# First loads of an eight-core transformer kernel shared out anew between two DMA queues

**Trace summary.** The page is one execution under the profiler, slowest core; times in us unless marked ns, Lnnn a source line. Parts: engine busy times, 40 slices in busy tenths (PEclk is TensorE's granted clock), DMA queues, the critical chain, the costliest instruction groups (busy, mean ns, idle before and its releaser), DMA issues.

```text
span 170.9 us, 4859 instructions; the slowest of 8 cores (169.3 to 170.9 us)
## 1 busy us (share of the span) xinstructions
PE 162.0 (95%) x1846; PEld 150.1 (88%) x1846; DVE 86.3 (51%) x272; ACT 89.6 (52%) x243; POOL 41.6 (24%) x124
## 2 busy tenths in 40 slices
PE   7999999999999899897999999999999899999994
PEld 7797899899976788786789999989998899999993
DVE  3577232333647887678764725337352463351112
ACT  3367966556495147045446393574838426733321
POOL 8113740750006403150057001320000410013000
PEclk9999999999999999999999999999999999999999
DMA  5799999899919990000000000000000000000000
GB/s 131 186 266 318 349 287 337 320 303 394 330 50 315 303 361 13 2 4 0 4 0 4 0 4 0 0 6 0 4 0 2 4 0 4 0 4 15 0 4 15
DMA packets 4230, 18.52 MB, mean 108 GB/s; under 512 B 736, under 2 KB 2288, under 8 KB 3568
## 3 DMA queue, kind: packets, MB, share of 16 engines
q1 hardware_dynamic: 3920, 17.97, 32.5%
q10 hardware_dynamic: 288, 0.25, 0.6%
HBM read 18.09 MB, written 0.13 MB: 107 GB/s over the span
## 4 chain that ended last, share of the span: by engine, by line
PE 57%; issue 14%; DMA 9%; DVE 6%; SPq 5%; ACT 4%; POOL 3%; ACTq 0%; DVEq 0%; POOLq 0%
PE psH L1238 20%; PE psY L1238 19%; PE psS L1238 15%; DMA heads<-in_heads 9%; SPq L685 4%; ACT probs L922 2%; DVE m_pad L1118 1%; ACT hT L973 1%; PE psM L1238 1%; DVE gated_h L1211 1%; DVE gated_h L1203 1%; POOL rstd_experts L771 1%; PE psS L1317 1%; ACT L931 1%; DVE rden L1127 1%
## 5 line engine op out<-in xcount | busy, mean ns | idle before, releaser
L973 ACT ACTIVATE hT<-psH,small 128x128 f32<-128x128 f32 x128 | 36.2, 370 | 24.6 <-PE psH L1238 23.4
L1238 PE MATMUL psH<-xnT,moeA 128*128 128x128 f32 x256 | 33.4, 276 | 0.0
L1238 PE MATMUL psY<-moeA,hT 128*128 128x128 f32 x224 | 31.0, 280 | 0.3 <-ACT hT L973 0.3
L1238 PEld LDWEIGHTS psH<-xnT,moeA 128*128 128x128 f32 x256 | 30.9, 192 | 0.0
L1238 PEld LDWEIGHTS psY<-moeA,hT 128*128 128x128 f32 x224 | 27.4, 191 | 1.4 <-ACT hT L973 0.5
L1180 DVE SCALAR_TENSOR_TENSOR x<-psY,comb,x 128x128 f32<-128x128 f32 x28 | 9.8, 348 | 20.9 <-PE psY L1238 18.5
L1238 PE MATMUL psY<-moeB,hT 128*128 128x128 f32 x128 | 18.4, 283 | 0.2
L771 POOL TENSOR_TENSOR rstd_experts<-mv_experts,half 128x1 f32<-128x1 f32 x8 | 4.5, 561 | 57.3 <-DVE mv_experts L1022 57.2
L969 ACT ACTIVATE hT<-psH 128x512 f32<-128x512 f32 x16 | 9.6, 597 | 16.9 <-PE psH L1238 10.5
L1238 PE MATMUL psH<-xnT,moeB 128*128 128x128 f32 x128 | 17.2, 277 | 0.2 <-ACT hT L973 0.2
L1238 PEld LDWEIGHTS psY<-moeB,hT 128*128 128x128 f32 x128 | 15.8, 191 | 1.7 <-issue 0.9
(11 more groups left out here) (174 smaller groups left out, 240.0 us busy)
## 6 DMA issues: line engine op xcount, KB each, us to landing
moeB<-in_moe SPq DMA_DIRECT2D x1, 4096.0 KB, 16.6
moeA<-in_moe SPq DMA_DIRECT2D x1, 4096.0 KB, 16.4
moeA<-in_moe SPq DMA_DIRECT2D x4, 512.0 KB, 9.3
moeA<-in_moe SPq DMA_DIRECT2D x2, 1024.0 KB, 14.1
gated_w<-in_gated SPq DMA_DIRECT2D x1, 1920.0 KB, 21.0
heads<-in_heads SPq DMA_DIRECT2D x3, 516.0 KB, 16.2
heads<-in_heads SPq DMA_DIRECT2D x3, 256.0 KB, 15.6
first<-in_first SPq DMA_DIRECT2D x1, 192.0 KB, 4.1
```

The source lines that it names most:

```text
L973: last = act.activation(dst[:, cols], bank[:, cols], ACT.Relu if i == 2 else ACT.Gelu, bias=b1)
L1238: return pe.matmul(o, l, r, start=start, stop=stop)
```

**Starting point.**

| | before |
|---|---|
| time, median of 3 runs | 172.32 us (172.3 to 172.38) |
| span of the profiled execution, slowest core (6) | 170.9 us |
| spans of the eight cores | 169.3 to 170.9 us |
| granted TensorE clock | 0.999 to 1.000 on all cores |
| TensorE busy | 162.0 us, 95% |

**Computes.**

```python
# block 0: windowed attention on the context, around p_t, inside its length
score = einsum('nqh,hk,nlk->nql', x_n, W_a, ctx)              # masked outside p_t +- 16 and beyond lens
align = softmax(score) * exp(-(idx - p_t)**2 / 128)
x = x + tanh([align @ ctx, x_n] @ W_c.T)
# blocks 1..3: attention with 16 heads of 8, scaled by tau, shifted by delta, keys and values from ctx
x = x + project(softmax(scores(q(x_n), k(ctx))) @ v(ctx))
# experts after each: 8 experts 128-512-128 (top 2 of the router, gelu), 16 gated experts in block 1
x = x + sum_e weight_e * (act(x_n @ W1_e + b1_e) @ W2_e + b2_e)
```

**Patch.** ScalarE's queue now carries four transfers: contexts, identity and places in one, both halves of W_c, the lengths, and x of sample 1. SyncE's queue carries x of sample 0 and W_a alone, and goes on to the key weights of the first attention. The waits follow: what read the places waits for the contexts' transfer, and what read W_c waits for the semaphore of its own transfer. In the same diff the planner, which computed each engine's order while the program was built, is replaced by the same order written out; the sequences of steps on all four compute engines are those of before, matmuls on zeros included, and only the head and the first lines of TensorE's list are shown.

```diff
         def _(sp):
             sp.dma_start(tok(x, 0), tok(t["x"], 0)).then_inc(s["x_in0"], 16)
-            load(sp, first, "first", FIRST["waT"].start, FIRST["wcT"].stop, "wa_in")
-            sp.dma_start(lens_i[:, :], t["lens"]).then_inc(s["lens_in"], 16)
-            sp.dma_start(tok(x, 1), tok(t["x"], 1)).then_inc(s["x_in1"], 16)
+            load(sp, first, "first", FIRST["waT"].start, FIRST["waT"].stop, "wa_in")
             load(sp, heads[0], "heads0", HEADS["wk"].start, HEADS_N, "heads_in0")
...
         def _(act):
-            load(act, first, "first", FIRST["ctxT"].start, FIRST["ident"].stop, "ctx_in")
-            load(act, first, "first", FIRST["iota"].start, FIRST_N, "places_in")
+            load(act, first, "first", FIRST["ctxT"].start, FIRST_N, "ctx_in")
+            load(act, first, "first", FIRST["wcT"].start, FIRST["wcT"].stop, "wc_in")
+            act.dma_start(lens_i[:, :], t["lens"]).then_inc(s["lens_in"], 16)
+            act.dma_start(tok(x, 1), tok(t["x"], 1)).then_inc(s["x_in1"], 16)
...
             def window_gauss(g):
                 cols = slice(g * KEYS, (g + 1) * KEYS)
-                act.wait_ge(s["places_in"], 16)
+                act.wait_ge(s["ctx_in"], 16)
...
             def window_tables():
-                dve.wait_ge(s["places_in"], 16)
+                dve.wait_ge(s["ctx_in"], 16)
                 dve.wait_ge(s["lens_in"], 16)
...
             def window_values():
-                pe.wait_ge(s["wa_in"], 16)
+                pe.wait_ge(s["wc_in"], 16)
                 pe.wait_ge(s["ctx_in"], 16)
...
             def window_mix_x(g):
-                pe.wait_ge(s["wa_in"], 16)
-
+                pe.wait_ge(s["wc_in"], 16)
                 pe.wait_ge(s["xwT_ready"], g + 1)
...
-            for name, *args in order["tensor"]:
-                do[name](*args)
+            for _ in range(8):
+                warm(-1)
+            window_front(0)
+            window_keys(0)
+            window_keys(1)
+            window_scores(0)
+            window_mix_x(0)
+            window_values()
+            for _ in range(3):
+                warm(-1)
+            window_front(1)
+            for _ in range(2):
+                warm(-1)
+            window_align(0)
+            window_scores(1)
```

More of the change, by code:

```diff
@@ L492, in build @@
 def build(nc, t, out):
-    order, _ = plan()
     ctx = ExitStack()
@@ L792, in weights @@
                 if f == 0:
-                    pool.wait_ge(s["places_in"], 16)
+                    pool.wait_ge(s["ctx_in"], 16)
                 pool.wait_ge(s["index_ready"], f + 1)
@@ L851, in _ @@
-            for name, *args in order["pool"]:
-                do[name](*args)
+            zero_values()
+            window_root(0)
+            window_root(1)
+            pair_keys(0)
+            experts_root(0, 0)
+            halves()
+            weights(0, 0)
+            key_bias(0)
+            experts_root(0, 1)
+            keys(0, 0)
+            keys(0, 1)
+            tau_of_rows()
+            query_bias(0)
+            keys(0, 2)
+            keys(0, 3)
+            pair_queries(0)
@@ new lines, in _ @@
+            pair_keys(1)
+            key_bias(1)
+            weights(0, 1)
+            key_bias(2)
+            pair_keys(2)
+            post_root(0)
+            query_bias(1)
+            query_bias(2)
+            heads_root(0, 0)
+            heads_bias(0, 0)
+            pair_queries(1)
+            pair_queries(2)
+            post_root(1)
+            heads_root(0, 1)
+            keys(1, 0)
+            heads_bias(0, 1)
+            keys(1, 1)
+            keys(1, 2)
+            experts_root(1, 0)
@@ new lines, in _ @@
+            keys(1, 3)
+            weights(1, 0)
+            experts_root(1, 1)
+            heads_root(1, 0)
+            heads_bias(1, 0)
+            weights(1, 1)
+            experts_root(2, 0)
+            for n in range(3):
+                keys(2, n)
+            heads_root(1, 1)
+            heads_bias(1, 1)
+            keys(2, 3)
+            weights(2, 0)
+            experts_root(2, 1)
+            weights(2, 1)
+            heads_root(2, 0)
+            heads_bias(2, 0)
+            experts_root(3, 0)
@@ new lines, in _ @@
+            gate(0, 0)
+            for k in range(4):
+                gelu(0, 0, 0, k)
+            for k in range(4):
+                gelu(0, 0, 1, k)
+            keys(0, 0)
+            for k in range(4):
+                gelu(0, 0, 2, k)
+            keys(0, 1)
+            comb_turned(0, 0)
+            for k in range(4):
+                gelu(0, 0, 3, k)
+            gelu(0, 0, 4, 0)
+            experts_front(0, 1)
+            for k in range(1, 4):
+                gelu(0, 0, 4, k)
+            for k in range(4):
+                gelu(0, 0, 5, k)
@@ new lines, in _ @@
+            for k in range(4):
+                gelu(0, 0, 6, k)
+            for k in range(4):
+                gelu(0, 0, 7, k)
+            gate(0, 1)
+            for k in range(3):
+                gelu(0, 1, 0, k)
+            comb_turned(0, 1)
+            gelu(0, 1, 0, 3)
+            for k in range(4):
+                gelu(0, 1, 1, k)
+            for k in range(4):
+                gelu(0, 1, 2, k)
+            for k in range(4):
+                gelu(0, 1, 3, k)
+            heads_front(0, 0)
@@ new lines, in _ @@
+            queries(0, 0)
+            for k in range(4):
+                gelu(0, 1, 4, k)
+            for k in range(4):
+                gelu(0, 1, 5, k)
+            for k in range(4):
+                gelu(0, 1, 6, k)
+            for k in range(4):
+                gelu(0, 1, 7, k)
+            exp_table()
+            exp(0, 0, 0)
+            exp(0, 0, 1)
+            keys(1, 0)
+            keys(1, 1)
+            heads_front(0, 1)
+            queries(0, 1)
+            experts_front(1, 0)
@@ new lines, in _ @@
+            gates(0, 0)
+            gates(0, 1)
+            gate(1, 0)
+            gates(0, 2)
+            exp(0, 1, 0)
+            gates(0, 3)
+            exp(0, 1, 1)
+            gates(0, 4)
+            for n in range(3):
+                spread_comb(0, n)
+            experts_front(1, 1)
+            gates(1, 0)
+            heads_front(1, 0)
+            gates(1, 1)
+            gate(1, 1)
+            queries(1, 0)
+            gates(1, 2)
+            spread_comb(1, 0)
+            spread_comb(1, 1)
@@ new lines, in _ @@
+            gates(1, 3)
+            spread_comb(1, 2)
+            gates(1, 4)
+            exp(1, 0, 0)
+            exp(1, 0, 1)
+            keys(2, 0)
+            keys(2, 1)
+            experts_front(2, 0)
+            for k in range(4):
+                gelu(2, 0, 0, k)
+            gelu(2, 0, 1, 0)
+            heads_front(1, 1)
+            gelu(2, 0, 1, 1)
+            gate(2, 0)
+            gelu(2, 0, 1, 2)
+            gelu(2, 0, 1, 3)
+            queries(1, 1)
+            for k in range(4):
+                gelu(2, 0, 2, k)
@@ new lines, in _ @@
+            comb_turned(2, 0)
+            for k in range(4):
+                gelu(2, 0, 3, k)
+            for k in range(4):
+                gelu(2, 0, 4, k)
+            exp(1, 1, 0)
+            exp(1, 1, 1)
+            for k in range(4):
+                gelu(2, 0, 5, k)
+            for k in range(4):
+                gelu(2, 0, 6, k)
+            experts_front(2, 1)
+            for k in range(4):
+                gelu(2, 0, 7, k)
+            gate(2, 1)
+            for k in range(4):
+                gelu(2, 1, 0, k)
@@ new lines, in _ @@
+            for k in range(4):
+                gelu(2, 1, 1, k)
+            heads_front(2, 0)
+            comb_turned(2, 1)
+            queries(2, 0)
+            for k in range(4):
+                gelu(2, 1, 2, k)
+            for k in range(4):
+                gelu(2, 1, 3, k)
+            for k in range(4):
+                gelu(2, 1, 4, k)
+            exp(2, 0, 0)
+            exp(2, 0, 1)
+            for k in range(4):
+                gelu(2, 1, 5, k)
+            for k in range(4):
+                gelu(2, 1, 6, k)
@@ new lines, in _ @@
+            experts_front(3, 0)
+            for k in range(4):
+                gelu(2, 1, 7, k)
+            gelu(3, 0, 0, 0)
+            gelu(3, 0, 1, 0)
+            heads_front(2, 1)
+            gate(3, 0)
+            queries(2, 1)
+            gelu(3, 0, 2, 0)
+            gelu(3, 0, 3, 0)
+            gelu(3, 0, 4, 0)
+            exp(2, 1, 0)
+            exp(2, 1, 1)
+            gelu(3, 0, 5, 0)
+            gelu(3, 0, 6, 0)
+            gelu(3, 0, 7, 0)
+            experts_front(3, 1)
@@ L1231, in _ @@
-            for name, *args in order["vector"]:
-                do[name](*args)
+            window_stats(0)
+            window_apply(0)
+            key_blocks()
+            window_tables()
+            window_mask(0)
+            window_shift(0)
+            window_stats(1)
+            window_apply(1)
+            window_gauss(0)
+            window_align(0)
```

(425 more changed lines are left out.)

522 lines of the change are left out of this document (117 added, 405 removed).

**Predicted.** The prediction took TensorE, busy 95% of the span, to bound the kernel, so most of 0.28 + 0.2 = 0.48 us saved should reach the end: 171.85 us, range 171.3 to 172.5.

**After the run.** Run time went up by 2.7%.

The changed kernel is slower: 177.09 us median (176.73 to 177.33) against 172.35 us for the kernel before (four runs of each), a ratio of 1.0267 (95% interval 1.0253 to 1.0281), 4.74 us more. The profiled execution took 176.73 us; its slowest core, core 0, spans 174.8 us, where the slowest core of before spanned 170.9 us. On the mean of the eight cores the span is 174.06 us against 170.23 us, 3.84 us more.

The account below looks back on a forecast made before the run.

Parts of the forecast that it names:

- the two gains that the forecast added up: TensorE's key product no longer waiting for W_a, 0.28 us, and its wait for sample 1's routing weights going, 0.2 us.
- The landing of the lengths and of x of sample 1: First 15 us: lengths, still third on their queue near 1.63 us, land unchanged, give or take half a microsecond.
- counter-case: Early key weights share DMA engines with lengths and x of sample 1, landing 1 us later: about 172.8 us; slower 0.14.
- The 0.48 us of slack: VectorE's shift of sample 1 at 11.28 us waited 0.48 us for TensorE's product, covering most of a later lengths landing.
- W_a in a transfer of its own, 0.28 us: TensorE's key product at 5.42 us: W_a, a third of 192 KB, lands before the engine is free, 0.28 us won.
- Weights asked for 0.95 us earlier, 0.2 us: Key weights asked for at 1.63, not 2.58 us; GpSimd's 6.4 us of waits and TensorE's 0.2 us routing-weights wait go.

**Why the prediction was wrong.**

The forecast was 171.85 us, 0.5 us faster, with a range of 171.3 to 172.5 us; it came out at 177.09 us. The kernel is slower because two small transfers that the first chain of work needs land about 3 us later than before, behind the large weights that are now asked for ahead of them or with them, and because TensorE, idle for that time, then works for some microseconds at half its clock. The first step below carries the miss; the clock was not in the forecast; of the two gains that the forecast added up, neither shows in the time.

**The landing of the lengths and of x of sample 1 (failed; the main cause).** The forecast took the lengths to land as before, half a microsecond to either side, because they stay third on their queue and are asked for at the same time (1.63 us before, 1.65 us after); its sum took x of sample 1 as unchanged too, without a reason. The time of asking on its own queue was the wrong thing to hold fixed. What counted was what had been asked for ahead of them or about then on either queue. In the kernel before, the 516 KB of key weights were asked for at 2.58 us, behind both small transfers; in the changed one at 1.63 us, ahead of both, and 512 KB of expert weights at 2.11 us, ahead of x of sample 1 at 2.13 us. On core 0 of the changed kernel the 1 KB of lengths took 7.8 us to land and the 64 KB of x 9.6 us. The limits of the window, made from the lengths, moved from 5.93 to 8.89 us and the statistics of sample 1 from 8.01 to 11.41 us, as means over the cores. Either transfer would have done most of this alone. On every core the statistics begin within 0.1 us of the landing of x (asking time plus duration). The lengths by themselves would have put them at 8.89 + 1.8 = 10.7 us, an estimate from the 1.8 us that VectorE's work between the two takes on cores 2 and 5, where it did not wait for x.

That this is the cause, five runs show. With the two small transfers put back ahead of the key weights, all else left changed, the kernel took 172.34 us (ratio 0.9995). With only the lengths put back, which also moved x of sample 1 ahead of the key weights in the order of asking, it took 172.28 us. With the key weights asked for only 0.67 us later it took 173.1 us. With the weights held back until both had landed, they landed in 3.0 and 3.4 us on ScalarE's unchanged queue (slowest core), though the kernel then took 175.47 us, as TensorE had to wait for the weights. And in the kernel before, moving the key weights ahead of the two small transfers on SyncE's own queue was enough to lose 1.92% (175.63 us). So the queue that a transfer is on was not the cause; what was asked for before it or about with it, on either queue, was. No run made the weights smaller, so that it is their bytes and not the number of their packets is not shown. The Trainium skill fits this in "DMA: Bandwidth & Descriptors", section "Issuing engines are not separate DMA queues": transfers started by different engines run on the same 16 DMA engines and interleave. The traces agree, with landings of 7.8 us (core 0 of the changed kernel) against 3.0 us (weights held back) for the same 1 KB on the same queue.

How exactly the two queues are merged stays open. The same page of the Trainium skill, section "Queues, rings and completion order", has each DMA engine take whole packets in turn from the queues that have work. What the run with the weights 0.67 us later shows fits this loosely: x of sample 1, asked for 0.17 us ahead of them, landed at 8.0 to 9.6 us, neither untouched nor as late as the 11.7 us of core 0 in the changed kernel. No run here separates turns by packet from an order by arrival.

**The size of the counter-case (too small).** The forecast named this mechanism, key weights that share the DMA engines with the lengths and x of sample 1, as its strongest way to a slower kernel, but at 1 us later and 172.8 us. It was about 3 us for the lengths and 3.4 us for x of sample 1. The 0.48 us of slack set against it was read on one core and at 11.28 us, behind the turning of x of sample 1. At that turning four of the eight cores had no slack even before the change: TensorE already waited there for VectorE, 1.86 us on core 2, 0.48 us on core 7 and 0.33 us on cores 1 and 4. Core 2:

```profile
9.91 0.30 PE L1258 MATMUL psY<-first,gated_h 128*128 128x128 f32 x1 [1.86 <-DVE gated_h L1048]
```

The DMA engines gave a hint before the change. From 4 to 6 us they were 46% busy on core 6 and 62% on the mean of the cores, and the lengths landed on core 6 just behind that lull, at 1.63 + 4.8 = 6.4 us. In the changed kernel they were 83% busy on core 0 and 79% on the mean.

**The clock (not in the forecast).** TensorE stood idle for 2.9 to 5.6 us in one piece, by core, the granted clock fell to 0.50, 1.2 GHz, and the way from turning x of sample 1 to the first expert matmul took 6.42 us instead of 5.16 us, as means over the cores. That is 1.26 us of the 4.39 us by which the first expert matmul is later; the other 3.13 us are the late landings. With 14 more matmuls on zeros in the gap the clock stayed at 1.00, the way took 5.16 us again, and the kernel 176.38 us; the 0.7 us between the medians lie within the noise of the two. "TensorE: Matmul & The Clock Gate" of the Trainium skill, section "What's actually happening", tells of a monitor that sets this clock by how busy the array has been; the traces of the changed kernel agree: on no core did the clock come down before the idle stretch. On six cores it fell inside it, on cores 3 and 7 behind its end (on core 3 near 13.9 us, where the stretch had ended at 12.71 us).

**W_a in a transfer of its own, 0.28 us (failed).** The forecast expected the third of the bytes to land before TensorE is free. It did not on the cores compared here: with 64 KB asked for instead of 192 KB, TensorE's key product on core 0 started at 5.35 us after 0.27 us of waiting for it, against 5.42 us and 0.28 us on the slowest core of before. On the mean of the cores it started 0.16 us earlier (5.27 against 5.43 us). With the small transfers put back and the rest of the change kept, it started 0.10 us earlier, and the time was that of before.

**Weights asked for 0.95 us earlier, 0.2 us (the waits went, but the reason is not shown).** The forecast took GpSimd's waits for later weights to go, and with them a wait of TensorE for the routing weights of sample 1. They went: from the first expert matmul to TensorE's product with these routing weights it took 17.55 us on core 6 and 17.72 us on the mean of the cores before, and 17.18 us on the mean in the changed kernel. This is the 0.5 us by which the loss shrinks from 4.39 us at the first expert matmul to 3.84 us in the spans. But all work was then some 4 us later, which by itself gives the weights more time. Where it was not later, with only the lengths put back and the weights asked for 0.47 us earlier than before, the same way took 17.40 us, against 17.43 us with both small transfers put back and the weights asked for as late as before. The key weights themselves landed at 7.9 us instead of 8.8 us, and TensorE first reads them at 11.66 us before the change (core 6), so for them the earlier landing was worth nothing.

**What to carry to other kernels.**

In these runs a small first load landed by what had been asked for before it and about with it on both queues, not by its place on its own. So ask for the small transfers that the first chain needs before the first large weights on any queue, and before moving a large one forward look up how long ahead of its reader it lands now: here the key weights landed 2.9 us before TensorE's first use of them (8.8 against 11.66 us). Where a late load opens an idle stretch on TensorE, add what the granted clock costs behind it, here 1.26 us on the mean of the cores.

**What the runs showed of the hardware.**

The same 1 KB on the same queue, behind the same transfers, took 2.8 to 4.1 us to land over the cores with nothing asked for behind it on the other queue, and 6.4 to 7.8 us with 516 KB asked for there 0.02 us ahead of it and 512 KB more 0.46 us behind it.

The pace of TensorE early in the kernel differs by core in a way that the clock column does not tell; why stays open. The kernel before, core 2, the same four matmuls that took 1.18 us on core 6:

```profile
5.42 0.68 PE L1238 MATMUL psS<-first 128*128 128x120 f32 x4 [0.38 <-DMA first<-in_first]
```

Both cores have a granted clock of 1.00 from 4 to 6 us in the stretches. Because the time is that of the slowest core, a mean gain can also vanish: with the two small transfers put back, the first expert matmul started 0.45 us earlier on the mean of the cores (14.00 against 14.45 us) but at 15.40 us on the slowest, and the time did not move.
